# Issuing the DMA of the transposed row maxima from ScalarE instead of SyncE

## The diff under test

The wait for `mT` and the DMA of `mT` into `q_stack` leave SyncE's program. ScalarE issues the same DMA, behind its own copy to `mT`, after a wait for the other transfers into `q_stack` of this batch and one for its copy.

```diff
--- before.py
+++ after.py
@@ -360,9 +360,6 @@
                     wait(sp, "x1_ready", b)
                     sp.dma_start(xres, a["x_tok"][b]).then_inc(S["xres_in"], 16)
 
-                    wait(sp, "mT_ready", b + 1)
-                    sp.dma_start(q_stack[MAX_ROW:MAX_ROW + 3, p], mT).then_inc(S["m_rows_in"], 16)
-
             pipeline(sp, body)
             sp.wait_ge(S["out_done"], 16 * B)
 
@@ -603,6 +600,9 @@
                     wait(act, "mT_mm", b + 1)
                     wait(act, "m_rows_in", 16 * b)
                     copy(mT, g_bank[1].bitcast(BF16)[0:3 * NH, 0:T], "mT_ready")
+                    wait(act, "q_stack_in", 16 * Q_DMAS * (b + 1))
+                    wait(act, "mT_ready", b + 1)
+                    s.dma_start(q_stack[MAX_ROW:MAX_ROW + 3, p], mT).then_inc(S["m_rows_in"], 16)
                 if M1:
                     if isinstance(b, int) and b == 1:
                         act.wait_ge(S["small_in"], 80)
```

## What the kernel has to compute

```python
def _L0_xattn_ref(query, key_value, query_mask, kv_mask, w_q, w_k, w_v, w_out):
    ...
    attn_mask = kv_mask[:, None, None, :] & query_mask[:, None, :, None]
    scale = 1.0 / jnp.sqrt(jnp.asarray(D_K, Q.dtype))
    scores = jnp.einsum('bhqd,bhkd->bhqk', Q, K) * scale
    scores = jnp.where(attn_mask, scores, jnp.finfo(scores.dtype).min)
    probs = jax.nn.softmax(scores, axis=-1)
    out = jnp.einsum('bhqk,bhkd->bhqd', probs, V)
    ...
    return out @ w_out

x = x + _L0_xattn_ref(_layernorm(x, axis=-1), ctx_1024, mask_BxS2_bf1, mask_BxS2_bk0, ...)
x = x + _L0_ffn_ref(_layernorm(x, axis=-1), ...)   # convolution, router, 8 experts, dense FFN
```

## Baseline

| | |
|---|---|
| median of 3 runs | 868.05 us (867.21 to 868.39) |
| profiled execution | 865.92 us, span 864.1 us |
| busy: TensorE / VectorE / ScalarE / GpSimd | 689.3 / 530.7 / 440.3 / 252.1 us |
| mean granted TensorE clock | 0.934 |
| share of the chain of waits held by this DMA | 5% |
| issue time of this DMA on SyncE (16 times) | 757 to 803 ns, median 775 ns |

### Its profile

The page is one execution under the profiler, slowest core; times in us unless marked ns, Lnnn a source line. Parts: engine busy times, 40 slices in busy tenths (PEclk is TensorE's granted clock), DMA queues, the critical chain, the costliest instruction groups (busy, mean ns, idle before and its releaser), DMA issues.

```text
span 864.1 us, 13774 instructions
## 1 busy us (share of the span) xinstructions
PE 689.3 (80%) x4226; PEld 473.6 (55%) x4226; DVE 530.7 (61%) x1124; ACT 440.3 (51%) x695; POOL 252.1 (29%) x403
## 2 busy tenths in 40 slices
PE   2337588888979797988879796979889797979784
PEld 2313345565747475655647574756657474656553
DVE  6444748485766758584857668584847666473531
ACT  1314264746555564647465555646464655556341
POOL 4220222323324142323233142423233241212211
PEclk9658589999999999999999999999999999999786
DMA  6640403041221304040312214040403122000000
GB/s 195 122 85 0 69 17 59 27 66 31 48 50 35 63 17 77 2 70 25 63 32 44 51 28 67 14 60 22 70 25 54 18 38 36 24 2 14 1 13 12
DMA packets 49074, 37.76 MB, mean 44 GB/s; under 512 B 7856, under 2 KB 40016, under 8 KB 48912
## 3 DMA queue, kind: packets, MB, share of 16 engines
q1 hardware_dynamic: 48224, 36.95, 21.6%
q10 hardware_dynamic: 816, 0.39, 0.4%
HBM read 16.98 MB, written 4.21 MB: 25 GB/s over the span
## 4 chain that ended last, share of the span: by engine, by line
PE 42%; DVE 23%; issue 15%; ACT 7%; DMA 5%; POOL 4%; SPq 2%; ACTq 1%; DVEq 1%; POOLq 0%
DVE mx L726 9%; PE e L954 6%; DMA q_stack<-mT 5%; PE e L955 5%; PE e L956 5%; PE g L1021 4%; DVE work L742 4%; ACT work L518 3%; PE sc L1006 3%; PE e L959 2%; DVE work L873 2%; PE g L954 2%; PE g L956 2%; PE g L965 2%; PE g L955 2%
## 5 line engine op out<-in xcount | busy, mean ns | idle before, releaser
L726 DVE TENSOR_REDUCE mx<-sc 128x4 f32<-128x1024 f32 x128 | 151.8, 1213 | 8.7 <-PE sc L989 8.7
L511 ACT ACTIVATE work<-e 128x512 f32<-128x512 f32 x128 | 74.6, 594 | 161.6 <-PE e L959 124.4
L518 ACT ACTIVATE work<-sc 128x1024 f32<-128x1024 f32 x128 | 124.2, 1027 | 20.3 <-PE sc L1006 20.0
L989 PE MATMUL sc<-k_stack,q_stack 97*128 97x256 bf16 x512 | 83.5, 290 | 49.2 <-DVE mx L726 48.9
L954 PE MATMUL e<-w_hi,u_hi 128*128 128x512 f32 x256 | 115.9, 453 | 0.0
L742 DVE SCALAR_TENSOR_TENSOR work<-work,rw 128x256 f32<-128x256 f32 x224 | 109.6, 551 | 9.4 <-ACT work L573 5.2
L1006 PE MATMUL sc<-q_stack,k_stack 100*128 100x512 bf16 x256 | 72.9, 400 | 49.0 <-DMA q_stack<-mT 38.1
L955 PE MATMUL e<-w_lo,u_hi 128*128 128x512 f32 x256 | 102.9, 402 | 0.0
L956 PE MATMUL e<-w_hi,u_lo 128*128 128x512 f32 x256 | 102.5, 400 | 0.0
L989 PEld LDWEIGHTS sc<-k_stack,q_stack 97*128 97x128 bf16 x512 | 46.5, 102 | 75.2 <-DVE mx L726 64.5
L718 DVE TENSOR_TENSOR hT_lo<-e,hT_hi 128x512 fp32r<-128x512 f32 x32 | 22.1, 691 | 82.3 <-ACT hT_hi L522 82.3
(11 more groups left out here) (178 smaller groups left out, 1585.2 us busy)
## 6 DMA issues: line engine op xcount, KB each, us to landing
q_stack<-qk_t SPq DMA_DIRECT2D x186, 64.0 KB
xin<-in_x_tok SPq DMA_DIRECT2D x16, 256.0 KB, 2.7
ctxin<-in_ctx_T SPq DMA_DIRECT2D x16, 256.0 KB, 2.8
xres<-in_x_tok SPq DMA_DIRECT2D x16, 256.0 KB, 4.5
out_y<-work SPq DMA_DIRECT2D x16, 256.0 KB, 2.1
k_stack<-qk_t SPq DMA_DIRECT2D x96, 32.0 KB
work<-in_w_experts SPq DMA_DIRECT2D x1, 2048.0 KB, 9.6
rope_q<-in_rope_q SPq DMA_DIRECT2D x1, 512.0 KB, 4.3
```

The source lines that it names most:

```text
L511: s.activation(ys[:, e % 4].rearrange("p a d -> p (a d)"), e_bank[e % 2], ACT.Silu).then_inc(S["ys_ready"], 1)
L518: s.activation(probs[:, r % 2, 2 * (c % 2):2 * (c % 2) + 2].rearrange("p g n -> p (g n)"), sc[c % 2], ACT.Exp).then_inc(S["exp_ready"], 1)
L726: v.tensor_reduce(mx[:, q, R * g:R * g + R], sc[(c + 1) % 2].rearrange("p (r n) -> p r n", r=R), axis=AX.X, op=ALU.max).then_inc(S["max_re ...
L989: last = t.matmul(sc[(c + 1) % 2][:, r * T:(r + 1) * T], q_stack[0:S_ROWS, p, R * g + r, q * P:(q + 1) * P], k_stack[0:S_ROWS, p, g], star ...
```

## Forecast, written ahead of the run

The prediction took the kernel to wait on the small transfer of the maxima, before the transposed scores. Middle iterations even, first batch earlier: 868.05 - 6.8 = about 861.3 us, range 859.3 to 865.3.

## On the chip

The kernel now needs 0.78% less time.

With the DMA issued by ScalarE the kernel takes 861.46 us (860.19 to 862.07, 4 runs) against 868.22 us before (867.21 to 868.76, 4 runs): a ratio of 0.9922, with a 95% interval of 0.9904 to 0.9939, or 6.76 us less.

What follows compares the result with a forecast made beforehand.

Steps and rivals of the forecast that it cites:

- The middle iterations come out even: Some 14 iterations after the first batch: SyncE already waits, so moving the issue changes each by within 0.1 us.
- the 0.1 us said: Middle iteration, ScalarE: the added issue of about 0.8 us makes the Silu slip by about 0.1 us.
- the way to the other side: Transfer 0.6 us longer or exponentials delayed 0.8 us: 15 iterations lose 9 us, kernel 870.3 us; chance of slower 0.04.
- The prediction's reason for the 2.68 us: Middle iteration, transfer of the maxima: expected to stay at 2.68 us, since nothing else is in flight then.
- The transfer takes between 2.7 and 4.6 us, so the scores start 5.8 to 7.7 us earlier: First batch: issued at about 53.3 behind the copy, so TensorE starts at 56.0 to 57.9 instead of 63.67.
- Nearly all of it is won: First batch: later steps follow the scores' start and no other engine holds them up, so about 6.8 us reaches the end.

## Looking back

### Why the prediction was right

**The main cause.** In the first batch ScalarE had the transposed maxima ready at 53.26 us, but SyncE issues in program order. One stack transfer of the next batch was being issued and six more and a load stood ahead, most of them at about 0.6 us each. SyncE came to the maxima at 59.03 us, and their transfer then took 4.6 us. Issued by ScalarE, the transfer starts 0.09 us after the copy and takes 3.4 us, so that the transposed scores start 3.57 us after the copy instead of 10.41 us, which is 6.84 us earlier. The kernel became 6.76 us faster (868.22 to 861.46 us). With ScalarE issuing only the first of the sixteen DMAs it took 861.69 us, and with ScalarE issuing the fifteen others 867.87 us, where the kernel before took 867.55 us on the same chip. This shows that the first batch alone holds the gain. With SyncE still issuing all sixteen, but the first of them ahead of that backlog, it took 860.31 us: the place in the order counts, not the engine.

**"The middle iterations come out even": right.** A SyncE that already waits issues 0.02 us after the copy, so there was nothing to win. ScalarE's issue of 0.72 us pushed its Silu by 0.15 us, a little more than the 0.1 us said, and its idle time before the first exponential, which shrank from 0.63 to 0.51 us, took that up. The fifteen DMAs moved alone gave a ratio of 0.9995 (0.9964 to 1.0027), so 0.6 us of loss in each, the way to the other side that the prediction named, didn't occur. In the traces TensorE's waits for these fifteen add up to 27.3 us before and after.

The prediction's reason for the 2.68 us, that nothing else is in flight then, was wrong. In the kernel before, SyncE issues two loads of 256 KB behind the maxima while their transfer (485.26 to 487.94) is under way:

```profile
486.75 0.35 SPq L281 DMA_DIRECT2D xin<-in_x_tok  x1
487.22 0.35 SPq L283 DMA_DIRECT2D ctxin<-in_ctx_T  x1
```

Loads issued that late didn't lengthen it. After the change they are issued at 474.24 and 474.67 us, 6.3 to 6.8 us ahead of the maxima, and the transfer takes 2.64 us.

**"The transfer takes between 2.7 and 4.6 us, so the scores start 5.8 to 7.7 us earlier": right.** It took 3.44 us. Its length went with what had been issued shortly before it, and not with who issued it. It took 4.59 us behind six stack transfers and a 256 KB load issued 0.5 us before it, 3.4 to 3.6 us behind stack transfers alone (3.44 and 3.52 us from ScalarE, 3.60 us from SyncE halfway through the backlog), and 2.79 us from SyncE with its other issues held back until 0.87 us after it. That the load ahead makes up the last 1 us is not shown by itself. The two loads issued behind the maxima, 0.85 and 1.33 us later, are not what does it: in the third batch they follow 0.82 and 1.30 us later and the transfer takes 2.73 us.

The Trainium skill, page "DMA: Bandwidth & Descriptors", section "Issuing engines are not separate DMA queues", says that DMAs of different issuers run on the same 16 engines and interleave, and that issuing from several saves only the sequencer's time. These numbers agree with both parts: ScalarE's transfer was about as slow among SyncE's stack transfers as SyncE's own, and an earlier place in SyncE's order gave the same gain. The section calls that time "usually small relative to the DMA itself". For this DMA alone it is 0.73 to 0.78 us of issue against 2.7 us of transfer. But the issues queued ahead of it add up: they came to 5.8 us, twice the transfer.

**"Nearly all of it is won": right.** Moving the DMA halfway up SyncE's program brought the scores 3.40 us forward and the kernel 2.85 us; moving it ahead of the backlog, 7.55 and 7.24 us. Within the scatter of the runs (1.0 to 6.1 us and 3.6 to 14.1 us less) the end follows the first batch's scores one to one. The chain of waits gives the reason: the pipeline is still filling, and the next exponentials, values and projections all hang on these scores. From the fourth to the last batch the period is 47.5 us both before and after.

**What the forecast left out.** The clock of TensorE. It goes with differences of microseconds between executions: in the profiled executions 2.3 us of a lead of 6.8 us were gone at the end, 1.8 us of them by the fourth batch: 1.2 us in the second, where the granted clock in answering stretches was 0.77 after the change and 1.00 before it, and the rest towards the fourth, where it was 0.57 to 0.88 against 1.00. With SyncE issuing ahead of its backlog the profiled execution kept its lead (-7.2 us at the second batch, -6.8 us at the end). With ScalarE issuing only the first DMA the profiled execution, the slowest of its four, lost most of it: -6.9 us at the second batch, -4.2 us at the last copy to `mT`, and -1.7 us at the end, where the clock in three stretches of 20 us from 800 us on was 0.60, 0.81 and 0.53 against 0.79, 0.78 and 0.73 before the change. So a single execution can hide the gain, and the repeated timings are what shows it. That the average over several runs came out within 0.2 us of the forecast is partly luck, since executions of one and the same kernel scattered by 1.6 to 8 us.

### What to carry to other kernels

A queue of DMA issues is an in-order engine of its own: for each urgent small transfer compare the time at which its data are ready with the time at which it is issued, and do so for the first and the last iterations as well as the middle ones, since the median of 16 shows nothing of one late issue. Where the gap was large in this kernel, another engine that was idle there and an earlier place in the same queue gave the same gain; where the queue was waiting already, moving the issue brought nothing. The fill stage, on which everything behind it hangs, passed the gain to the end nearly one to one.

### What the runs showed that was not expected

The issue from ScalarE started 0.09 us after its own copy in the middle iteration and in the first batch, against 0.02 us for a waiting SyncE. This is offset in the middle iteration by a transfer of 2.64 against 2.68 us.

SyncE's input loads of 256 KB each moved forward in the middle iterations, by 7.5 us against the copy in the one shown, to right behind `xres`, and their median time to landing rose from 2.7 and 2.8 us to 4.4 and 4.5 us. No engine waited for them in the middle iterations. Timeline of SyncE's queue after, where they stand at 426.20 and 426.68 us, ahead of the copy at 432.20 us; before the change they stood behind the DMA of the maxima (438.10 and 438.69 us, copy at 436.61 us):

```profile
425.58 0.34 SPq L361 DMA_DIRECT2D xres<-in_x_tok  x1
426.20 0.33 SPq L281 DMA_DIRECT2D xin<-in_x_tok  x1
426.68 0.33 SPq L283 DMA_DIRECT2D ctxin<-in_ctx_T  x1
```

A small displacement changes which stretches run at full clock. After the scores of the first batch the clock rises from half (0.50, which is 1.2 GHz of 2.4) to full in the three traces compared here (full from 64 us on after the change, from 72 us on before it), but 12.06 us pass from the scores to the next copy to `xT_hi` after the change (57.69 to 69.75) and 12.86 us before (63.67 to 76.53). In the run with SyncE ahead of its backlog it was 13.17 us (56.14 to 69.31). What decides the moment of the rise was not tried.
